# Idle matmuls moved to the two ends of a transformer block, and mask matmuls paired

**Profile.** The page is one execution under the profiler, slowest core; times in us unless marked ns, Lnnn a source line. Parts: engine busy times, 40 slices in busy tenths (PEclk is TensorE's granted clock), DMA queues, the critical chain, the costliest instruction groups (busy, mean ns, idle before and its releaser), DMA issues.

```text
span 238.1 us, 7274 instructions
## 1 busy us (share of the span) xinstructions
PE 226.4 (95%) x2752; PEld 139.2 (58%) x2752; DVE 201.1 (84%) x498; ACT 191.7 (81%) x433; POOL 93.6 (39%) x154
## 2 busy tenths in 40 slices
PE   6999999999999999999999999999999999999913
PEld 2686864774744545565666556656666666756511
DVE  2599999999999999999999999999898898810234
ACT  2385796987989888899898877599889899999720
POOL 7788926958225530214900020065120135345030
PEclk9999999999999999999999999999999999999975
DMA  5500000000000000000100000010000000000000
GB/s 153 156 6 0 6 4 3 3 3 3 0 3 5 3 0 4 0 3 3 47 3 2 4 0 4 4 44 3 1 3 4 5 1 25 0 28 4 0 22 25
DMA packets 6818, 3.48 MB, mean 15 GB/s; under 512 B 1656, under 2 KB 6656, under 8 KB 6784
## 3 DMA queue, kind: packets, MB, share of 16 engines
q1 hardware_dynamic: 6208, 2.56, 3.8%
q10 hardware_dynamic: 576, 0.46, 0.7%
HBM read 1.84 MB, written 1.05 MB: 12 GB/s over the span
## 4 chain that ended last, share of the span: by engine, by line
PE 91%; ACT 3%; DMA 2%; issue 1%; DVE 1%; POOL 1%; ACTq 0%; POOLq 0%; DVEq 0%
PE ctx_ps L1179 28%; PE ps L1154 21%; PE ps L1139 20%; PE ps L1199 5%; PE ps L1240 4%; PE ps L1271 3%; PE ps L1162 2%; PE ps L1233 2%; PE ps L1255 2%; PE ps L1249 2%; DMA w_sb<-in_L_attn_Wq 2%; ACT probs L804 1%; PE ps L1262 1%; PE ctx_ps L1187 1%; ACT w_sb L870 1%
## 5 line engine op out<-in xcount | busy, mean ns | idle before, releaser
L919 DVE TENSOR_REDUCE part_max<-ps 128x1 f32<-128x512 f32 (+3 forms) x288 | 170.0, 652 | 5.3 <-PE ps L1154 3.9
L804 ACT ACTIVATE probs<-ps 128x512 f32<-128x512 f32 x208 | 103.8, 608 | 11.0 <-PE ps L1139 10.1
L1154 PE MATMUL ps<-k_stack,q_stack 48*128 48x512 f32 (+6 forms) x320 | 81.7, 419 | 0.1
L1139 PE MATMUL ps<-q_stack,k_stack 64*128 64x256 f32 (+3 forms) x512 | 73.7, 317 | 0.1
L1179 PE MATMUL ctx_ps<-probs,v_aug 128*32 128x256 f32 (+3 forms) x1024 | 73.4, 399 | 0.0
L1139 PEld LDWEIGHTS ps<-q_stack,k_stack 64*128 64x128 f32 x512 | 52.3, 185 | 18.0 <-DVE part_max L919 7.8
L1154 PEld LDWEIGHTS ps<-k_stack,q_stack 48*128 48x128 f32 (+1 forms) x320 | 42.7, 184 | 24.2 <-DVE part_max L919 11.5
L801 ACT ACTIVATE probs<-ps 128x512 f32<-128x512 f32 (+3 forms) x96 | 40.5, 508 | 3.9 <-PE ps L1139 3.2
L774 POOL TENSOR_SCALAR_AFFINE_SELECT probs<-probs 128x512 f32<-128x512 f32 x32 | 20.2, 638 | 53.0 <-ACT probs L804 40.6
L1179 PEld LDWEIGHTS ctx_ps<-probs,v_aug 128*32 128x32 f32 x1024 | 25.8, 109 | 22.1 <-issue 6.1
L1162 PE MATMUL ps<-mask_half,ident_half 64*128 64x64 bf16 x256 | 23.1, 195 | 0.0
(11 more groups left out here) (100 smaller groups left out, 171.0 us busy)
## 6 DMA issues: line engine op xcount, KB each, us to landing
x_sb<-in_L_attn_hidden_states SPq DMA_DIRECT2D x3, 256.0 KB, 6.3
q_stack<-max_row SPq DMA_DIRECT2D x32, 2.0 KB
out_x<-result SPq DMA_DIRECT2D x2, 256.0 KB, 2.3
out_x<-result SPq DMA_DIRECT2D x4, 128.0 KB, 1.8
x_sb<-in_L_attn_hidden_states SPq DMA_DIRECT2D x2, 128.0 KB, 3.4
wmod<-in_L_wmod ACTq DMA_DIRECT2D x1, 256.0 KB, 5.0
q_stack<-max_row SPq DMA_DIRECT2D x16, 4.0 KB
wmod<-in_L_wmod ACTq DMA_DIRECT2D x1, 128.0 KB, 2.9
```

What stands on the lines that cost most here:

```text
L804: drained(act.activation(probs[:, :, prob_columns(b)].rearrange("p (n e) q -> p e n q", e=2)[:, e], bank.rearrange("p (n q) -> p n q", n=2 ...
L919: dve.tensor_reduce(part_max[:, n % 2, i, heads[0]:heads[-1] + 1:2, c], banks[:, 0, 0:len(heads) * width].rearrange("p (e k) -> p e k", k= ...
L1139: last = pe.matmul(out_at, k_stack[at:at + TILE, p, j * P:(j + 1) * P], q_stack[at:at + TILE, p // 2, tile + q0 // P:tile + tiles, p % 2, ...
L1154: last = pe.matmul(banks[:, 0, m * width:(m + 1) * width], q_stack[at:at + max_rows, p // 2, tile, p % 2, :], k_stack[at:at + max_rows, p, ...
```

**Starting point.**

- time, median of 3 runs: 238.07 us (237.72 to 238.26)
- the profiled execution: 239.92 us, span 238.1 us
- TensorE matmul busy (PE): 226.4 us, 95%
- VectorE busy (DVE): 201.1 us, 84%
- ScalarE busy (ACT): 191.7 us, 81%
- GpSimd busy (POOL): 93.6 us, 39%
- chain of waits: PE 91%, ACT 3%, DMA 2%

**Computes.**

```python
# x: (1, 2048, 128); 8 heads of 16; 8 experts
sa, ca, ga, sb, cb, gb = split(silu(c) @ wmod)             # ga, gb kept at least 0.25 from zero
h = layernorm(x) * (1 + ca) + sa
q, k, v = h @ Wq.T, h @ Wk.T, h @ Wv.T                     # per head
x = x + ga * softmax(where(causal, q @ k.T / 4, -inf)) @ v
h = layernorm(x) * (1 + cb) + sb
p = softmax(h @ gate_W.T)                                  
tpi = (p > 0.3).astype(int)
cnt[e] = number of entries of tpi that equal e             # so only e = 0 and e = 1 can count
x = x + gb * (sum_e cnt[e] * p[e] * (h @ expert_W[e].T)) @ out_W.T
```

**Patch.** Four things. The idle matmuls: ten at the start in place of eight, none before the first norm's transposes, two before the first projection as before, and a new step of fourteen that comes in TensorE's order after the last context's transposes and ahead of the last block's second norm. The masks: a maxima unit that holds two heads in one bank (up to 256 columns each) gets one pair of mask matmuls that reach over both heads, in place of a pair for each head. There only the first head's matmul starts the bank. `estimate` returns other durations for maxima steps and for the new step, so `plan` may give other banks.

```diff
-WARM = (8, 1, 2)
+WARM = (10, 0, 2, 14)
...
     if kind == "maxima":
         w = maxima_width(s[1], s[2], s[4])
-        t = w / 2.4 + 18 + (95 if s[4] == key_chunks(s[1]) - 1 else 0)
-        return [(s[3][0] % 2, t * len(s[3]))], [("vec", len(s[3]) * w * 1.042 + 63)], 145
+        t = (w / 2.4 + 18) * len(s[3]) + (70 + 27 * len(s[3]) if s[4] == key_chunks(s[1]) - 1 else 0)
+        return [(s[3][0] % 2, t)], [("vec", len(s[3]) * w * 1.042 + 63)], 145
...
-        return [(None, WARM_NS * WARM[s[1]])], [], 0
+        return [(None, (213 if s[1] == 3 else WARM_NS) * WARM[s[1]])], [], 0
...
-    contexts = [s for n in range(NI) for s in context_steps(n)]
+    contexts = [s for n in range(NI) for s in context_steps(n)] + [("warm", 3)]
...
+    needs[("warm", 3)] = [("context_t", NI - 1)]
...
-    "SPPPPPSSSPSSSSSSPPPPCFSSSSSFFFFPPPFCSSSFSSSPPPPPPPCCFFFCCFFFFFFFFFFFFFF")
+    "SPPPPPSSSPSSSSSSPPPPCFSSSSSFFFFPPPFCSSSFSSSPPPPPPPCCFFFCCCFFFFFFFFFFFFFF")
...
-                                         start=True, stop=c < diagonal_chunk)
-                        if c == diagonal_chunk:
-                            pe.wait_ge(const_ready, CONSTS["halves"])
-                            for half in range(2):
-                                column = (m + 1) * width - P + half * TILE
-                                last = pe.matmul(banks[:, 0, column:column + TILE],
-                                                 ident_half[at:at + TILE, half, :], mask_half[at:at + TILE, half, :],
-                                                 start=False, stop=half == 1)
+                                         start=m == 0 or c < diagonal_chunk, stop=c < diagonal_chunk)
+                    if c == diagonal_chunk:
+                        pe.wait_ge(const_ready, CONSTS["halves"])
+                        by_head = banks[:, 0, 0:len(heads) * width].rearrange("p (e k) -> p e k", k=width)
+                        for half in range(2):
+                            column = width - P + half * TILE
+                            last = pe.matmul(by_head[:, :, column:column + TILE], ident_half[at:at + TILE, half, :],
+                                             mask_half[at:at + TILE, half, :].unsqueeze(1).broadcast_to(
+                                                 [TILE, len(heads), TILE]), start=False, stop=half == 1)
```

**Effect.** Change in run time: -0.87%.

The kernel after takes 235.9 us (median of 6, 235.73 to 236.59), against 238.07 us before in the same runs (as in the runs above): the ratio is 0.9913, 95% interval 0.9894 to 0.9931, about 2.1 us. One thing has to be known to read the traces: the executions of the kernel before spread (237.7 to 239.8 us, and a few of 243 us or more that are left out), and the one whose trace is shown above took 239.92 us, 1.85 above the median, while the trace of the kernel after is of an execution of 235.73 us. So the spans, 238.1 and 234.0 us, differ by 4.1 us, twice what the medians do.

The account below looks back on a forecast made before the run. The prediction took TensorE's own stream, busy 95% of the span, to bound the kernel. Savings of 0.9 + 0.8 + 0.2, about 1.9 us, gave a likeliest 236.2 us, range 235.2 to 237.6.

Parts of the forecast that it names:

- the sum: Whole kernel: 0.9 us at the start, 0.8 at the end and 0.2 from the masks, about 1.9 us saved.
- an estimate of a few ns saved on each of 64: Mask matmuls: 256 become 192 with the same columns, overlapping with others, saving 0.2 us.
- an early rise: Start: without a TensorE gap, double speed comes before the first projection, saving about 0.86 us more; chance 60%.
- Its own cases: Start: net 0.2 us saved without double speed before the first projection, 1.1 us with it.
- The other side: Middle: other banks released later by VectorE's maxima lose 2.5 us, ending at 238.7; chance of slower 0.06.

**Why the prediction came out, and why its sum did not.**

The time, 235.9 us, lies near the 236.2 forecast, but that is luck: two errors of opposite sign nearly cancel. The forecast gave 0.9 us to the idle matmuls at the start, 0.8 to those at the end and 0.2 to the masks, where the runs give 0.2 at most in the median, 0.67, and 1.7 to 1.8.

**The main cause is the mask matmuls.** With the idle matmuls alone the kernel takes 237.57 us, and adding the paired masks with their banks gives the 235.9 of the kernel after, 1.7 us; with the pairs put back for each head, and all else as after, it takes 237.68, 1.8 us more. Banks are not behind it: with the old banks under the new masks the span is 234.3 us in the median, against 234.05, so they give some 0.25 us. The traces of the kernel with a pair per head and of the kernel after draw apart by 1.46 us between 6 and 206 us, for 64 matmuls fewer, and in the 55.50 us from 54.11 and 53.26 on, where both have the same 46 mask matmuls, not at all.

**Where the sum failed: "an estimate of a few ns saved on each of 64".** The forecast took a mask matmul's price to be its columns, which the change keeps, and only a few ns beside them to be saved. Measured are 23 ns for each matmul left out, 46 for each of the 32 merged units. Columns do cost something: the second matmul of a pair starts 40 ns after the first with 64 columns each, and 67 ns with 128. The 64 columns more add 27 ns, so by an estimate from these two numbers some 13 of the 40 ns do not go by columns and are saved with each matmul left out. The other 10 of the 23 ns lie between the mask matmuls and their neighbours. The chain's shares by line are coarser but point the same way, first the kernel with a pair for each head, then the kernel after:

```profile
by line: PE ctx_ps L1180 28.3%; PE ps L1155 20.9%; PE ps L1140 19.8%; PE ps L1200 4.6%; PE ps L1241 3.3%; PE ps L1163 2.5%; PE ps L1234 2.4%; PE ps L1272 2.4%; PE ctx_ps L1188 1.9%; PE ps L1256 1.9%; PE ps L1250 1.7%; issue 1.4%; ACT probs 
```

```profile
by line: PE ctx_ps L1181 29.5%; PE ps L1155 20.8%; PE ps L1140 20.0%; PE ps L1201 4.7%; PE ps L1242 3.4%; PE ps L1273 2.7%; PE ps L1235 2.4%; PE ps L1164 2.0%; PE ctx_ps L1189 1.9%; PE ps L1257 1.9%; PE ps L1251 1.7%; issue 1.2%; PE ps L126
```

The masks (L1163, L1164) go from 2.5% of 235.6 us to 2.0% of 234.0, 5.9 to 4.7 us, 1.2 us less; 5.9 us over 256 and 4.7 over 192 is 23 and 24 ns each on average, although a third of the 192 are twice as wide. The maxima matmuls beside them (L1155) give some 0.5 us more (20.9% and 20.8% are 49.2 and 48.7 us). A step of 0.1% is 0.24 us, and a chain can leave TensorE (that of the first kernel runs over ScalarE for 2.08 us at 204.71), so these differences are rough. The profile's page of before had such a price: its chain gives the masks 2% of 238.1 us, 19 ns for each of 256, and a quarter of them was to go, 1.2 us. The Trainium skill, page "TensorE: Matmul & The Clock Gate", section "Back-to-back issue gap", says that in a stream of weight loads and matmuls both set the spacing, and that the formula by columns counts too little where a matmul is small. The traces here agree, with the 40 ns of a mask matmul of which columns account for 27. Whether the rest is the weight load, the change of operands, the issue, or the order (the merged pair comes behind both heads' maxima matmuls, not between them), was not taken apart.

**The start: the late rise is real, its cause and its weight were wrong.** The forecast read from the trace of before that TensorE runs at half rate until about 10 us. It held the pause of 0.7 us ahead of the weights' transposes responsible, and gave 60% to an early rise that would save 0.86 us once ten idle matmuls close the pause. Its own cases, 1.1 us with the rise and 0.2 without, make 0.74 by these chances, not the 0.9 of the sum. With eight idle matmuls first in place of ten there is a late execution: the first projection takes 1.86 us on the chain, and the kernel is 1.1 us late from there to the end. But the median of that kernel is 236.09, only 0.2 above, and its shortest execution (235.67) is as short as the kernel after, so by the times the rate rises early in most executions anyhow. Nor is it the pause: full rate began at 9.85 us in that execution, whose pause was 0.22 us, and at 4.67 us in an execution of the kernel before with a pause of 0.75 us. What sets the moment is open; in the five traces with ten idle matmuls it lies between 4.19 and 6.36 us, always ahead of the first projection. The trace of before that the forecast read was a long one, 239.92 us where the median was 238.07, as its own time said; the forecast took the rows of one execution for the kernel's. Against an ordinary execution of the kernel with the new idle matmuls and the masks of before, that trace is 1.46 us behind by 13 us and only 0.13 more at 206, so what makes it long lies at the start. What the ten matmuls do is to make the time steady: with the new idle matmuls and the masks of before eleven of twelve executions lie between 237.31 and 237.78, where the kernel before spreads to 239.8. The same page of the Trainium skill, section "The HAM clock gate (the "warmup" mystery)", says that the number of slow matmuls at a kernel's start differs between runs of one kernel; the rise at 4.67, 9.85 and 10.66 us after eight idle matmuls is in keeping with that.

**The end: right.** The forecast, 0.8 us, had the clock kept up by the idle matmuls and the gates' last product as the new bound. Without the fourteen the kernel takes 236.57 us, 0.67 more, its granted clock falls to 0.50 before the last norm's transposes, and the last experts take 1.94 us in place of 1.07. In the kernel after the experts are done at 229.7 and the gates' last product at 230.16, so that bound is real.

**The other side: did not happen.** The forecast feared that other banks would lengthen the middle by 2.5 us. 325 of 687 steps change the number of their bank, but only 43 follow another step in it, and the old banks give the span of the new ones within 0.3 us.

**What stays open.** The single parts sum to 2.6 us (1.8, 0.67 and 0.2), the whole is 2.1 to 2.3, and the idle matmuls alone bring 0.47 where their end alone is worth 0.67. So the start of the change may cost an ordinary execution some 0.2 us; the old start (eight, one, two) was not tried under the new masks, and no trace of an ordinary execution of the kernel before was had.

**What to carry to other kernels.**

Price a small matmul that is to be left out by what its line takes in the chain of waits, divided by its count, not by its columns alone: here it paid to merge narrow matmuls into one bank into fewer wide ones although the columns stayed the same. Before rows of a trace go into a sum, set the profiled execution's own time beside the median of the runs; where they differ by more than the effect in question, the rows at the start and the end, where the clock moves, may belong to that execution alone. Idle matmuls that fill a wait ahead of a short serial tail are worth what the tail's matmuls lose at half rate, as long as the chain then isn't held by another engine.

**What was not expected of the hardware.**

At the start the windows of the granted clock do not show the half rate. In the execution with eight idle matmuls first they (stretch, length, TensorE busy, granted clock, DMA share, GB/s) read 1.00 while sixteen project matmuls take 1.93 us there and 1.07 us four microseconds later:

```profile
6.00:8.00 2.00, 1.97 (x10) 1.00 0.95 305
8.00:10.00 2.00, 2.00 (x18) 1.00 0.45 135
...
12.00:14.00 2.00, 2.00 (x32) 1.00 0.00 0
```

The trace holds no record of the clock before its first rise, at 9.85 us in this execution and at 5.67 in the kernel after, and the windows count what has no record as 1.00. At the end the same column does show the half rate, as 0.50 with the experts at 1.94 us. So ahead of the first record the rate is read from the duration of equal matmuls: an idle matmul of 512 columns takes 0.445 us of the chain at the start (4.45 us for ten) and 0.227 us in the tail (3.18 us for fourteen): the two levels, 1.2 and 2.4 GHz.

The idle matmuls at the end do not always hold the clock. The executions of the kernel after with a mean granted clock of 0.992 to 0.994 have spans of 233.8 to 234.1 us; the two with 0.986 and 0.989 have 234.6 and 234.5. A mean of 0.986 over 234.6 us is 6.6 us at half rate; in one piece up to the end, by an estimate, it begins at 228.0 us, before the last experts. Whether that is what makes those two longer is not shown: with the new idle matmuls and the masks of before, an execution with 0.986 has a span of 235.8 us, and so has one with 0.994.
